# Earlier first scores, 16-bit ternary scratch and earlier row loads in a ternary transformer layer

## What was changed

The first slot's scores, its row maximum and its exponential are placed ahead of the last two V units. Pieces NA+4 to NA+7 of w1 are made ternary one half in each of slots 0 to 7 of the last group, where it was both halves in each of slots 0 to 3. Pieces from NA+8 to the end of w1 go through int16 scratch `wn`, and their staging tile is free after the first pass. The attention rows are loaded at unit 5 of the `f` before, not at unit 0. The extremes of h are reduced tile by tile in the last units of FFN1.

```diff
+ROUND16 = range(NA + 8, NA + N1)
...
+    wn = [at(f"wn{i}", 1024, I16, 136 + 2 * i) for i in range(2)]
...
-                s.wait_ge(v_tern.sem, v_tern.at(("read", m, 1) if m < NA else (m, 1)))
+                s.wait_ge(v_tern.sem, v_tern.at(("read", m, 1) if m < NA or m in ROUND16 else (m, 1)))
...
-                if t == 0 and 3 <= f <= 10:
-                    q = f - 3
+                if t == 5 and 2 <= f <= 9:
+                    q = f - 2
...
-                near = wqn[n % 6][:, lo:hi] if n < NA else wi[stage(n)][:, lo:hi]
+                if n < NA:
+                    near = wqn[n % 6][:, lo:hi]
+                elif n in ROUND16:
+                    near = wn[h][:, :]
+                    if n > ROUND16.start:
+                        v.wait_ge(v_tern.sem, v_tern.at((n - 1, h)))
+                else:
+                    near = wi[stage(n)][:, lo:hi]
...
             k_evac(0, 9)
+            row_max(0)
             tern(7)
...
-                    if s < 4:
-                        tern_half(NA + 4 + s, 0)
-                        tern_half(NA + 4 + s, 1)
+                    if s < 8:
+                        tern_half(NA + 4 + s // 2, s % 2)
...
+            def row_ext(u):
+                t = u % NT
+                v.wait_ge(v_run.sem, v_run.at(u))
+                v.tensor_reduce(hst[:, t:t + 1], rmx[:, t * 512:(t + 1) * 512], op=ALU.max,
+                                axis=AX).then_inc(v_small.sem, v_small.up())
+                v.tensor_reduce(hst[:, 8 + t:9 + t], rmn[:, t * 512:(t + 1) * 512], op=ALU.min,
+                                axis=AX).then_inc(v_small.sem, v_small.up())
...
                 run_ext(u - 2)
+                if u >= 123:
+                    row_ext(u - 3)
             run_ext(126)
+            row_ext(125)
             run_ext(127)
-            v.wait_ge(v_run.sem, v_run.n)
-            v.tensor_reduce(hst[:, 0:8], bass.AP(rmx, 0, [[NT * 512, P], [512, NT], [1, 512]]), op=ALU.max,
...
+            row_ext(126)
+            row_ext(127)
...
             a.wait_ge(v_small.sem, v_small.at("dqv2"))
+            exponent(0)
             qv_evac(0, 18)
...
+                if n == 18:
+                    scores(0)
+                unit(0, j)
```

More of the change, by code:

```diff
@@ L753, in k_evac, with row_max @@
                                     ALU.mult).then_inc(v_k.sem, v_k.up((gr, j)))
+            def row_max(sg):
+                gr, hd, i = slot_of(sg)
+                v.wait_ge(p_s.sem, p_s.at(sg))
+                if sg >= 2:
+                    v.wait_ge(a_exp.sem, a_exp.at(sg - 2))
+                v.tensor_reduce(mx[:, sg % 2:sg % 2 + 1], sp_[:, 0:nblk(i) * P], op=ALU.max, axis=AX,
+                                negate=True).then_inc(v_nb.sem, v_nb.up())
+                v.wait_ge(v_nb.sem, v_nb.n)
+                v.tensor_tensor(nb[:, sg % 2:sg % 2 + 1], mx[:, sg % 2:sg % 2 + 1], qs[:, i:i + 1],
+                                ALU.mult).then_inc(v_nb.sem, v_nb.up(sg))
             def tern(n):
@@ L841, in _ @@
                         wscale_fin(2, ac[0][:, 0:1], float(C * C), 1.0e-5)
[L842 to L849, removed]
+                    if sg >= 1:
+                        row_max(sg)
                 if 1 <= sg <= NSLOT:
@@ L909, in _ @@
                 run_ext(u - 2)
+                if u >= 123:
+                    row_ext(u - 3)
             run_ext(126)
+            row_ext(125)
             run_ext(127)
-            v.wait_ge(v_run.sem, v_run.n)
-            v.tensor_reduce(hst[:, 0:8], bass.AP(rmx, 0, [[NT * 512, P], [512, NT], [1, 512]]), op=ALU.max,
-                            axis=AX).then_inc(v_small.sem, v_small.up())
-            v.tensor_reduce(hst[:, 8:16], bass.AP(rmn, 0, [[NT * 512, P], [512, NT], [1, 512]]), op=ALU.min,
-                            axis=AX).then_inc(v_small.sem, v_small.up())
+            row_ext(126)
+            row_ext(127)
             v.wait_ge(a_sq.sem, a_sq.at(127))
@@ L1079, in _, with exponent @@
             a.wait_ge(v_small.sem, v_small.at("dqv"))
+            def exponent(sg):
+                gr, hd, i = slot_of(sg)
+                a.wait_ge(v_nb.sem, v_nb.at(sg))
+                if sg >= 2:
+                    a.wait_ge(p_t.sem, p_t.at((sg - 2, 1 if nblk(slot_of(sg - 2)[2]) > 8 else 0)))
+                if sg >= 4:
+                    a.wait_ge(v_nb.sem, v_nb.at(("ri", sg - 4)))
+                a.activation(pr[sg % 2][:, 0:nblk(i) * P], sp_[:, 0:nblk(i) * P], AF.Exp,
+                             bias=nb[:, sg % 2:sg % 2 + 1], scale=qs[:, i:i + 1],
+                             accum_out=rsum[:, sg % 4:sg % 4 + 1]).then_inc(a_exp.sem, a_exp.up(sg))
             qv_evac(0, 4)
@@ L1114, in _ @@
                 g, s = divmod(sg, 16)
[L1115 to L1124, removed]
+                if 1 <= sg < NSLOT:
+                    exponent(sg)
                 if sg >= 2:
@@ L1279, in unit @@
                 m.then_inc(p_u.sem, p_u.up((gr, j)))
[L1281 to L1288, removed]
             def scores(sg):
@@ L1303, in scores @@
                     p_s.sem, p_s.up(sg))
+            for n, j in enumerate(FIRST):
+                if n == 12:
+                    x_t(6)
+                if n == 15:
+                    x_t(7)
+                if n == 16:
+                    te.wait_ge(v_xT.sem, v_xT.at((7, 1, 1)))
+                if n == 18:
+                    scores(0)
+                unit(0, j)
             def probs_t(sg, b):
@@ L1367, in _ @@
                         p_sc.sem, p_sc.up(2))
-                if sg < NSLOT:
+                if 1 <= sg < NSLOT:
                     scores(sg)
```

## The program it belongs to

```python
def _bitlinear_attn(x, w):   # 8-bit activations by row, ternary weights
    xq = clip(round(x * s), -128, 127) / s            # s = 127 / max|row|
    wq = clip(round(w / mean|w|), -1, 1) * mean|w|
    return einsum('bnc,oc->bno', xq, wq)

xn = layernorm(x)                                     # x: (4, 2048, 2048)
qkv = bitlinear(xn, w_qkv)                            # 16 heads of 128
attn = softmax(where(causal, q @ k.T * SCALE, NEG))
att_out = bitlinear(attn @ v, w_proj)
h = gelu(bitlinear(layernorm(xn), w1) + b1)           # 8192 wide
ffn_out = bitlinear(layernorm(h), w2) + b2
return x + att_out + ffn_out
```

## Where the time went without the edit

| | us |
|---|---|
| time, median of 3 runs | 2170.58 (2170.14 to 2172.44) |
| the profiled execution | 2170.79, span of its slowest core 2169.3 |
| spans of the eight cores | 2155.7 to 2169.3 |
| TensorE matmul busy | 1887.2 (87%) |
| VectorE busy | 1368.8 (63%) |
| ScalarE busy | 1078.9 (50%) |
| wi<-ws, first ternary pass, float32 to int32, x288 | 251.5, mean 873 ns |
| wr<-wi, second pass, int32 to fp8, x160 | 111.9, mean 699 ns |
| wqn<-ws, first pass for the attention weights, float32 to int16, x96 | 71.6, mean 746 ns |
| wq<-wqn, second pass, int16 to bf16, x96 | 42.2, mean 440 ns |

### Profiler output for the unedited kernel

How to read it: one execution, slowest core, us unless ns; L and a number is a source line. 1 busy time by engine, 2 the same in 40 slices (tenths; PEclk the granted TensorE clock), 3 DMA queues, 4 the chain that set the end, 5 groups by cost and what they waited for, 6 DMA issues and landing times.

```text
span 2169.3 us, 35877 instructions; the slowest of 8 cores (2155.7 to 2169.3 us)
## 1 busy us (share of the span) xinstructions
PE 1887.2 (87%) x11992; PEld 1052.4 (49%) x11992; DVE 1368.8 (63%) x2224; ACT 1078.9 (50%) x1629; POOL 376.5 (17%) x528
## 2 busy tenths in 40 slices
PE   0321889999999999998889999899899999999997
PEld 0220455656666575757444444444355544444443
DVE  3881656555555556566568888888877496646461
ACT  4986326666666675766465556554368700000000
POOL 0100000011010101010003222222111053324150
PEclk9655999999999999999899999999999999999999
DMA  9999446776777776676337777676599687675541
GB/s 307 326 327 329 147 161 230 247 271 247 269 259 251 256 277 247 250 253 237 137 103 248 250 260 275 215 273 223 184 297 298 204 264 250 193 209 203 195 155 39
DMA packets 84980, 507.92 MB, mean 234 GB/s; under 512 B 11968, under 2 KB 12224, under 8 KB 33984
## 3 DMA queue, kind: packets, MB, share of 16 engines
q1 hardware_dynamic: 35712, 252.89, 34.4%
q0 software_dynamic: 44480, 235.96, 31.3%
q10 hardware_dynamic: 4608, 16.78, 2.6%
HBM read 463.63 MB, written 41.94 MB: 233 GB/s over the span
## 4 chain that ended last, share of the span: by engine, by line
PE 68%; DVE 10%; DMA 10%; issue 6%; ACT 4%; DVEq 0%; POOL 0%; SPq 0%; ACTq 0%; POOLq 0%
PE bk L1456 20%; PE bk L1349 10%; PE ac L1275 9%; PE ac L1261 8%; DMA ws<-wa 5%; PE bk L1432 5%; PE ac L1268 4%; PE op L1327 3%; DMA ss<-wa 3%; PE tp L1314 3%; PE sp L1301 2%; PE ac L1349 2%; DVE wi L593 2%; DMA ql<-o_d 1%; DVE zz L812 1%
## 5 line engine op out<-in xcount | busy, mean ns | idle before, releaser
L1456 PE MATMUL bk<-w2q,hqT 128*128 128x512 fp8e4 x2048 | 450.4, 382 | 5.1 <-DVE ao L992 5.1
L1349 PE MATMUL bk<-wr,xf 128*128 128x512 fp8e4 x1792 | 392.9, 382 | 12.2 <-DVE wr L600 12.2
L593 DVE TENSOR_SCALAR wi<-ws,wsc 128x1024 int32<-128x1024 f32 x288 | 251.5, 873 | 127.9 <-PE bk L1456 118.9
L1456 PEld LDWEIGHTS bk<-w2q,hqT 128*128 128x128 bf16 x2048 | 200.4, 98 | 251.6 <-issue 16.5
L1009 ACT ACTIVATE ss<-ss 128x2048 f32<-128x2048 f32 x144 | 274.7, 1909 | 20.6 <-DMA ss<-wa 13.4
L1349 PEld LDWEIGHTS bk<-wr,xf 128*128 128x128 bf16 x1792 | 175.3, 98 | 225.5 <-issue 19.6
L1122 ACT ACTIVATE pr<-sp,nb,qs 128x2048 bf16<-128x2048 f32 (+7 forms) x128 | 167.8, 1311 | 233.9 <-DVE nb L848 233.8
L1275 PE MATMUL ac<-wq,xqT 128*128 128x256 bf16 x2048 | 233.1, 274 | 5.2 <-ACT qT L1071 3.1
L1261 PE MATMUL ac<-xqT,wq 128*128 128x512 bf16 x1024 | 233.6, 384 | 3.3 <-DVE wq L597 3.3
L845 DVE TENSOR_REDUCE mx<-sp 128x1 f32<-128x2048 f32 (+7 forms) x128 | 173.6, 1357 | 69.3 <-PE sp L1302 68.7
L1275 PEld LDWEIGHTS ac<-wq,xqT 128*128 128x128 bf16 x2048 | 198.9, 98 | 29.7 <-issue 5.7
(11 more groups left out here) (154 smaller groups left out, 2258.4 us busy)
## 6 DMA issues: line engine op xcount, KB each, us to landing
ws<-w SPq DMA_DIRECT2D x128, 1024.0 KB, 6.8
ss<-w POOLq DMA_DIRECT2D x110, 1024.0 KB, 7.5
ws<-wa SPq DMA_DIRECT2D x75, 1024.0 KB, 9.1
ss<-wa SPq DMA_DIRECT2D x18, 1024.0 KB, 13.6
sz<-w POOLq DMA_DIRECT2D x18, 1024.0 KB, 8.2
ss<-wp POOLq DMA_DIRECT2D x16, 1024.0 KB, 7.3
h_d<-hr POOLq DMA_DIRECT2D x128, 128.0 KB, 4.7
ws<-wp SPq DMA_DIRECT2D x16, 1024.0 KB, 7.5
```

Of the source, the lines that this page charges most:

```text
L593: v.tensor_scalar(near, ws[stage(n)][:, lo:hi], wsc[:, 4 + col:5 + col], 1.0, ALU.mult, ALU.min).then_inc(v_tern.sem, v_tern.up(("read", n ...
L1349: m = te.matmul(acc[:, :], xf[t][:, cc * P:(cc + 1) * P], wr[f % 2][:, cc * 512:(cc + 1) * 512], start=(cc == 0), stop=(cc == CC - 1))
L1456: m = te.matmul(bk[t][:, :], hqT[q][t][:, (fc % 16) * P:(fc % 16 + 1) * P], w2q[n % 8][:, e * 512:(e + 1) * 512], start=(fc == 0), stop=(f ...
```

## A guess before measuring

The prediction took TensorE, busy for 87% of the span, to bound the kernel. Terms of 6, 9, 14 and 2 us sum to 31 us off 2170.6; with some lost to closer transfers it said 2142 us, range 2130 to 2157.

## Timing with the edit

Faster: a run takes 1.4% less time than it did.

| | before | after |
|---|---|---|
| median of all four executions, us | 2170.85 | 2140.66 |
| undisturbed executions, us | 2170.14 to 2172.44 (4) | 2137.84 to 2141.96 (3), median 2139.36 |
| spans of the eight cores, us | 2155.7 to 2169.3 | 2126.3 to 2137.8 |

The ratio is 0.9856, 95% interval 0.9836 to 0.9875: 31 us less.

A forecast was written before the change was run, and what follows sets the result against it.

The forecast's parts named there:

- Rows sooner: FFN1: attention rows loaded three units sooner end VectorE's eight waits, 32.6 us, and TensorE's waits behind them; 14 us off.
- waits inside units for free banks: FFN1: with VectorE behind, TensorE waits 12.2 us for weights and more inside units for free banks; no separate size.
- w1 pieces half by half: Last head group: late w1 piece asked for at slot 6, 1.4 us less ternary work in each first slot; 9 us off.
- first premise: Whole kernel: TensorE is busy for 87% of the span, so only its own gaps are worth anything; four are touched.
- 16-bit scratch: FFN1: second ternary pass shortens from 0.69 to perhaps 0.45 us, only helping VectorE catch up; no microseconds of its own.
- First scores ahead of the last V units: Start of attention: TensorE's 6.7 us wait before the second slot's scores goes, maximum and exponential under V units; 6 us off.
- the forecast 1 us for the K eviction: Start of attention: early scores bring one new wait of about 1 us for the last K eviction.
- three ternary pieces ahead of the first row maximum: Start of attention: VectorE made three weight pieces ternary before the first row maximum, so TensorE stood 6.7 us.
- Extremes reduced tile by tile: End of FFN1: spreading two 4.4 us reductions uses VectorE's slack but delays last evictions; perhaps 2 us kept.
- The way to the other side: FFN1 starves for weights, early scores stall TensorE and drop its clock: 2176 us; slower by over 0.2% given 0.02.

## Afterwards

### Why the prediction was right, and where it was not

The forecast was 2142 us. The kernel took 2140.7 where it had taken 2170.9, a ratio of 0.9856, which is 31 us less. The main cause is the load of the attention rows three units sooner: about half of the 31 us.

**Rows sooner, counted as 14 us: 15.5 measured.** On the slowest core VectorE had stood still for 32.6 us in eight waits for these rows (30.5 in the mean of eight cores). It feeds TensorE with ternary weights, so TensorE stood 12.2 us in six waits on that core (10.2 in the mean), and some of its matmuls ran slower, for another 5.3 us in the mean. With the load at unit 5 of the round before, no wait is left and TensorE is busy for the whole of that stage. With the load alone put back, the stage took 410.9 us instead of 394.4; with the load alone moved in the kernel of before, it took 394.9 instead of 409.9 and the kernel 2154.7 us. About half of VectorE's waits did not show in TensorE's time. The forecast also named waits inside units for free banks; the trace lists none in that stage, and the slower matmuls stand in their place.

**w1 pieces half by half, counted as 9 us: 10.8 measured.** At slot 3 of the last head group VectorE had waited 6.8 us for a piece that was queued behind the reloads of the FFN rows, and TensorE 8.3 for VectorE. Both halves back in slots 0 to 3 gave 122.8 us for that group, against 111.6 with the change and 122.4 before. With only the late piece left in its new place, it took 113.6. So the wait for one piece is the most of it, and less ternary work in each slot gives about 2 us. What the forecast left out is TensorE's clock: on the slowest core of before the unit behind the gap of 8.25 us took 4.70 us, and 3.62 without the gap. In the mean of eight cores the granted clock of the group rose from 0.90 to 0.93 of full speed, and the same matmuls took 2.7 us less.

So the forecast's first premise, that only gaps of TensorE are worth anything, is too narrow: about 8 of the 26 us of these two stages came back as faster matmuls.

**16-bit scratch, counted as help for VectorE: wrong.** The step that failed was to take 0.45 us for the second ternary pass of w1, as if the 440 ns of the pass from int16 to bf16 held for one from int16 to fp8. It took 695 ns, against 699 from int32, and the first pass 748 ns to either type. Neither the narrower type nor the earlier release of the staging tile gave anything: with both undone the kernel took 2135.6 to 2141.0 us and FFN1 394.8 us, against 394.4. The Trainium skill (DVE: opcode table, instruction layouts, handler registers and perf-mode slots, section 7, Perf-mode slots) has the rule: the fastest mode of an operation of one source needs two bytes at source and destination both, and one with an fp8 stream reaches two elements in a cycle. The traces agree: 1024 columns took 440 ns with bf16 behind int16, and 695 to 709 with fp8 behind either. The forecast had given this part no microseconds of its own, so the sum did not suffer.

**First scores ahead of the last V units, counted as 6 us: 3.6 to 5 measured.** The wait of 6.7 us at the second slot's scores is gone, and the forecast 1 us for the K eviction is there (1.08). With the scores put back alone, the wait was 7.1 us again and the stretch 5 us longer. The term that was too large left out the probability copies behind: TensorE now waits for them for 1.4 to 3.5 us, over the eight cores, against 0.2 before. VectorE's waits for weight pieces, which stand ahead of these copies, are about as long as before (1.0 to 4.1 us against 1.1 to 3.9) and were also there with the scores put back (3.3 to 5.9). They lay beside TensorE's long wait then, and now they reach it. That this is why the copies are late is read from the order in the trace; no run undid it alone. The forecast's three ternary pieces ahead of the first row maximum were two in the trace, from 304.5 to 309.2 us: the first of them was done before the scores were there.

**Extremes reduced tile by tile, counted as 2 us: 1.5 measured in the output projection, and 0.9 of it lost in FFN2.** The output projection took 148.5 and 148.3 us in the two kernels without this part and 146.2 to 147.0 in the six with it. With FFN2 added, it was 607.5 and 607.2 us without and 605.9 to 606.9 with it. No run undid this part alone, so the cause of this difference was not shown. TensorE's wait behind the reductions was 7.4 us on all eight cores before and 5.2 to 7.7 after, 6.4 in the mean. What the forecast left out is ScalarE: on core 2, where the wait stayed at 7.4, VectorE was done sooner but then waited 3.6 us instead of 1.4 for a square root, which ScalarE began only after it had issued its loads of h.

**The way to the other side** did not come about. FFN1 moved 254 GB/s after against 244 before, with no wait for a weight piece in it, and the wait of the early scores for the K eviction was 1.0 to 1.3 us.

### What to carry to other kernels

A helper engine's long wait is worth what the bottleneck engine then loses, here 15.5 of 30.5 us in the mean of eight cores: read both, and the slower matmuls besides the gaps, which were 5.3 of the 15.5. Where one DMA queue carries bulk reloads, ask which later load of the same queue is needed first, and move its consumer behind the reloads; one such piece was worth 9 us. Moving work ahead uncovers the next engine in line: here ScalarE at the end of FFN1, and VectorE's copies at the start of attention. Look at all cores before a wait is called new. Before narrowing a scratch type for speed, look for a row with the same types at both ends of the operation: the destination can decide the rate.

### What was not expected of the hardware

- VectorE's pass of 128x1024 to fp8 took 695 ns from int16 and 699 from int32; to bf16 from int16 it took 440. The pass from float32 took 748 to int16 and to int32.
- After a gap of 8.25 us, TensorE took 4.70 us for 16 matmuls that take 3.62 otherwise; after one of 9.93 us, with both halves put back, 5.65. After gaps of 1.4 to 2.5 us in FFN1 it was mostly not slower (52 matmuls in 11.38 us), and after one of 2.00 us it was (13.07, at a granted clock of 0.88). In the run with only the late piece moved, a unit took 4.97 us with no wait above 1.2 us close before it.
